# Mixture steps of an early-fusion encoder: source rows in three buffers, one load per pair in place of two

**Trace summary.** One profiled execution on the slowest core, in us unless ns is written; L12 is line 12 of the kernel. 1 busy time (PEld: TensorE's weight loads), 2 busy tenths in 40 slices (PEclk: granted clock), 3 DMA queues, 4 the chain that ended last, 5 costly groups with the idle time before them and its releaser, 6 DMA issues.

```text
span 3266.7 us, 62293 instructions
## 1 busy us (share of the span) xinstructions
PE 2740.3 (84%) x21021; PEld 1912.3 (59%) x21021; DVE 2344.5 (72%) x5883; ACT 1638.1 (50%) x5659; POOL 768.8 (24%) x871
## 2 busy tenths in 40 slices
PE   3759999999999999859999999999999998798700
PEld 2435666666666666536666666666666666577500
DVE  3548888888888888827777777777777776666644
ACT  2328787778777777713343344444433343255400
POOL 0000000000000000013333443333333332376500
PEclk9869999999999999969999999999999998699855
DMA  7110110011001100044444445445445444366676
GB/s 199 44 33 14 35 31 27 27 33 33 27 27 30 35 27 27 23 133 139 140 155 148 146 140 154 149 154 156 150 150 154 154 153 125 100 196 188 202 246 229
DMA packets 251493, 353.58 MB, mean 108 GB/s; under 512 B 34791, under 2 KB 218258, under 8 KB 246826
## 3 DMA queue, kind: packets, MB, share of 16 engines
q1 hardware_dynamic: 220970, 289.80, 29.2%
q0 software_dynamic: 27072, 57.96, 5.8%
q10 hardware_dynamic: 3136, 1.84, 0.3%
HBM read 193.42 MB, written 160.25 MB: 108 GB/s over the span
## 4 chain that ended last, share of the span: by engine, by line
PE 23%; DMA 12%; DVE 8%; issue 7%; POOL 4%; ACT 1%; SPq 1%; DVEq 0%; POOLq 0%
PE wide L1865 7%; DMA out<-arena 3%; DMA expert_queries<-arena 3%; PE bank_p L1872 3%; PE bank_c L1872 3%; PE wide L1912 2%; DMA arena<-expert_queries,qidx 2%; POOL arena L775 2%; PE wide L1901 2%; POOL token_rows L796 1%; DMA token_rows<-arena 1%; DVE arena L1439 1%; DVE arena L1338 1%; PE bank_h L1919 1%; DVE arena L1437 1%
## 5 line engine op out<-in xcount | busy, mean ns | idle before, releaser
L877 ACT ACTIVATE arena<-arena 128x165 f32<-128x165 f32 x1536 | 646.0, 425 | 125.1 <-DVE arena L1246 125.1
L1240 DVE TENSOR_TENSOR arena<-wide,decay 128x990 f32<-128x990 f32 x256 | 302.9, 1183 | 102.0 <-PE wide L1712 102.0
L1865 PE MATMUL wide<-ow,arena 128*110 128x256 f32 x1536 | 349.4, 385 | 7.3 <-DVE arena L1439 5.8
L1865 PEld LDWEIGHTS wide<-ow,arena 128*110 128x110 f32 x1536 | 266.8, 177 | 78.3 <-DVE arena L1439 17.7
L1246 DVE TENSOR_REDUCE arena<-arena 128x6 f32<-128x990 f32 x256 | 300.4, 1173 | 0.1
L725 POOL COPY arena<-arena 128x192 f32<-128x192 f32 x128 | 40.9, 350 | 1075.7 <-DVE arena L1262 1075.7
L877 ACT ACTIVATION_READ_ACCUMULATOR arena<-arena 128x1 f32 x1536 | 292.0, 190 | 0.0
L775 POOL DMA_INDIRECT arena<-expert_queries,qidx x192 | 205.3, 1069 | 135.8 <-DMA expert_queries<-arena 86.8
L1257 DVE COPY arena<-bank_h 128x384 f32<-128x384 f32 (+1 forms) x384 | 210.1, 547 | 1.8 <-PE bank_h L1734 1.6
L752 POOL DMA_INDIRECT routed_rows<-xnf,rows_u x192 | 192.4, 1002 | 61.8 <-issue 56.1
L796 POOL DMA_INDIRECT token_rows<-arena x180 | 176.8, 982 | 93.1 <-issue 51.6
(11 more groups left out here) (265 smaller groups left out, 6230.5 us busy)
## 6 DMA issues: line engine op xcount, KB each, us to landing
expert_queries<-arena SPq DMA_DIRECT2D x96, 440.0 KB
masks<-onehot_rows SPq DMA_DIRECT2D x32, 1320.0 KB, 8.2
rel_span<-arena SPq DMA_DIRECT2D x64, 493.5 KB, 3.9
arena<-routed_rows SPq DMA_DIRECT2D x180, 128.5 KB
arena<-h_rows SPq DMA_DIRECT2D x64, 330.0 KB
arena<-token_rows SPq DMA_DIRECT2D x64, 330.0 KB
h_rows<-arena SPq DMA_DIRECT2D x32, 330.0 KB
arena<-rel_span SPq DMA_DIRECT2D x128, 82.5 KB
```

The costliest lines, as they stand in the source:

```text
L877: last = nc.scalar.activation(row, row, ACT.Exp, bias=lmax[:, place, 3 * (j % 2) + s:3 * (j % 2) + s + 1], scale=1.0, accum_out=sums[:, s, ...
L1240: nc.vector.tensor_tensor(lsc[:, place].rearrange("p s (h k) -> p h s k", h=2), both, same, ALU.mult).then_inc(ls_taken, 1)
L1865: i = mm(ACC[j // 2][0:TT, (j % 2) * D:(j % 2 + 1) * D], lhs(j), rhs, start=seq_start and j != 1, stop=last_, skip_group_check=True)
```

**Timings so far.**

| what | value |
|---|---|
| time, median of 3 runs | 3266.55 us (3266.47 to 3272.86) |
| profiled execution: its time / its span | 3268.49 us / 3266.7 us |
| TensorE matmul busy over the span | 2740.3 us (84%) |
| VectorE busy over the span | 2344.5 us (72%) |
| stretch 2000 to 2700 us (mixture steps): TensorE, VectorE busy | 671.24, 532.56 of 700 us |
| the same stretch: granted clock, DMA share, rate | 0.98, 0.49, 152 GB/s |
| loads of source rows in the mixture steps | 64 of 330.0 KB |
| query stores in the mixture steps | 96 of 440.0 KB |

**Task.**

```python
def _L0_ffn_ref(src, ...):
    res = src
    xn = _layer_norm(src, ln1_w, ln1_b)
    x = res + _moa(xn, ...)              # 8 attention experts, 2 for each row
    res = x
    xn = _layer_norm(x, ln2_w, ln2_b)
    return res + _moe_ffn(xn, ...)       # 16 feed-forward experts, 2 for each row

h = _L0_tok_ref(x, ...)
h = jnp.concatenate([h, txt], axis=1)
h = h + _L0_attn_ref(_layernorm(h, axis=-1), ...)
h = h + _L0_ffn_ref(_layernorm(h, axis=-1), ...)
return h
```

**Change tried.** The source rows get a third buffer, chosen by n % 3 instead of n % 2, in the place that `hr` had, so that all other tiles keep their addresses. The load into `hr` and its semaphore are gone: the residual reads the rows of pair n from `hm`, where they were loaded two steps before. The load of `hm` for pair n+2 no longer waits for `src_ready`; it stands behind the wait for `resid_ready` that the store ahead of it has.

```diff
-        hm = within("late", [TT, 2, 3, D])
-        hr = within("late", [TT, 3, D])
+        hm = within("late", [TT, 3, 3, D])
...
-        hm_in = [sem(f"hm_in{b}") for b in range(2)]
-        hr_in = sem("hr_in")
+        hm_in = [sem(f"hm_in{b}") for b in range(3)]
...
                 if late:
                     sp.wait_ge(resid_ready, at(sp, n * 1))
                     sp.dma_start(resid_dram[...], resid[:, :, :]).then_inc(stored, 16)
-                if now:
-                    sp.dma_start(hr, h1_dram[bass.ds(n * PAIR, PAIR), :]...).then_inc(hr_in, 16)
                 if ahead2:
-                    if k is None or k >= 0:
-                        sp.wait_ge(src_ready, at(sp, n + 1))
-                    sp.dma_start(hm[:, par], h1_dram[bass.ds(n * PAIR + 2 * PAIR, PAIR), :]...).then_inc(hm_in[par], 16)
+                    b = (n + 2) % 3
+                    sp.dma_start(hm[:, b], h1_dram[bass.ds(n * PAIR + 2 * PAIR, PAIR), :]...).then_inc(hm_in[b], 16)
...
-                        last = nc.scalar.activation(xn[:, j, :], hm[:, par, j, :], ...)
+                        last = nc.scalar.activation(xn[:, j, :], hm[:, (n + 2) % 3, j, :], ...)
...
-                        last = nc.scalar.activation(src[:, par, j, :], hm[:, par, j, :], ...)
+                        last = nc.scalar.activation(src[:, par, j, :], hm[:, (n + 2) % 3, j, :], ...)
...
-                dve.wait_ge(hm_in[par], at(dve, n * 8 + 16 - 8 * par))
+                dve.wait_ge(hm_in[n % 3], 16 * (n // 3 + 1))
                 for j in range(3):
-                    link(nc.vector.bn_stats(stA[:, j, :], hm[:, par, j, :]))
+                    link(nc.vector.bn_stats(stA[:, j, :], hm[:, n % 3, j, :]))
...
-                dve.wait_ge(hr_in, at(dve, n * 16 + 16))
+                dve.wait_ge(src_ready, n + 1)
...
-                nc.vector.tensor_tensor(resid[:], x2[:], hr, ALU.add).then_inc(resid_ready, 1)
+                nc.vector.tensor_tensor(resid[:], x2[:], hm[:, n % 3], ALU.add).then_inc(resid_ready, 1)
```

More of the change, by code:

```diff
@@ L602, in mixture_step @@
                     sp.dma_start(resid_dram[bass.ds(n * PAIR - PAIR, PAIR), :].rearrange("(c p) d -> p c d", p=TT), resid[:, :, :]).then_inc(stored, 16)
-                if now:
-                    sp.dma_start(hr, h1_dram[bass.ds(n * PAIR, PAIR), :].rearrange("(c p) d -> p c d", p=TT)).then_inc(hr_in, 16)
                 if ahead2:
-                    if k is None or k >= 0:
-                        sp.wait_ge(src_ready, at(sp, n + 1))
-                    sp.dma_start(hm[:, par], h1_dram[bass.ds(n * PAIR + 2 * PAIR, PAIR), :].rearrange("(c p) d -> p c d", p=TT)).then_inc(hm_in[par], 16)
+                    b = (n + 2) % 3
+                    sp.dma_start(hm[:, b], h1_dram[bass.ds(n * PAIR + 2 * PAIR, PAIR), :].rearrange("(c p) d -> p c d", p=TT)).then_inc(hm_in[b], 16)
                 if ahead:
@@ L1017, in mixture_step @@
                     for j in range(3):
-                        last = nc.scalar.activation(xn[:, j, :], hm[:, par, j, :], ACT.Identity, bias=nbA[:, 1, j:j + 1], scale=rsA[:, 1, j:j + 1])
+                        last = nc.scalar.activation(xn[:, j, :], hm[:, (n + 2) % 3, j, :], ACT.Identity, bias=nbA[:, 1, j:j + 1], scale=rsA[:, 1, j:j + 1])
                     last.then_inc(xn_ready, 1)
@@ L1025, in mixture_step @@
                     for j in range(3):
-                        last = nc.scalar.activation(src[:, par, j, :], hm[:, par, j, :], ACT.Identity, bias=nbA[:, 0, j:j + 1], scale=rsA[:, 0, j:j + 1])
+                        last = nc.scalar.activation(src[:, par, j, :], hm[:, (n + 2) % 3, j, :], ACT.Identity, bias=nbA[:, 0, j:j + 1], scale=rsA[:, 0, j:j + 1])
                     last.then_inc(src_ready, 1)
```

**Estimate beforehand.** The prediction took the link from query store through gather to TensorE as the bound: 0.4 to 0.5 us saved in each of 23 steps, about 10 us, giving 3256.5 us, between 3243 and 3269.

**Effect.** The edit saved 0.58% of the run time.

The kernel with the change takes 3251.36 us, against 3267.57 us for the kernel before (medians of 8 runs each): ratio 0.9942, 95% interval [0.9923, 0.9961], so 0.6% faster. The spans of the two profiled executions differ by 18.9 us (3266.7 and 3247.8).

What follows compares the result with a forecast made beforehand.

Steps and rivals of the forecast that it cites:

- the link: Mixture steps, middle of the chain: query tile finished, its store lands in 4.81 us, GpSimd gathers, TensorE turns the gathered rows.
- The size of the shift: Query stores, behind the removed 330 KB load: worth about 1.25 us of transfer, so they land 0.5 to 1.2 us earlier.
- How the gain is spread: TensorE's waits for gathered rows: 23 of about 1 us, about half to go, 0.4 to 0.5 us in each step.
- The ceiling: TensorE's wait for gathered rows, 27.1 us less a single 4.4 us wait: at most 22.7 us over 23 waits.
- The case against: Earlier gathers and stores meet other transfers or a VectorE link; 0.2 us more in 32 steps, 3273 us; slower: chance 0.08.

**Why the prediction was right, and what it mis-sized.**

The forecast was a faster kernel, 3256.5 us; measured were 3251.36 (before 3267.57), a gain of 16.2 us where 10 were forecast. The direction and the link were right for the stated reason; that the size came near is in part luck, as the steps below show.

**Main cause.** The removed 330 KB load stood in SyncE's order just ahead of the stores that carry the queries to memory. GpSimd gathers rows of these in six pieces a step, TensorE's first turn of gathered rows needs the first, third and fifth of them, and at about that time VectorE runs its mask products (attention output times the experts' masks, 1.53 us each). Without the load the stores land earlier, and GpSimd's first gather starts 6.11 us after VectorE's query add instead of 6.49 (mean of 31 steps). With that lead the fifth gather is in more steps issued before VectorE begins the mask products, and the steps in which TensorE waits 1.8 us or more for gathered rows fall from 9 to 3. With the load put back alone, unread, the kernel took 3266.45 us, ratio 1.0 to before. With both loads kept and the second only moved behind later stores it took 3255.33 us, ratio 0.9947 against the change's 0.9942. So the place of the load in the queue made the difference; its bytes in the later place, the third buffer and the dropped wait made none that could be measured. That the long waits carry the time is read from the traces: from one step's query add to the next step's, an ordinary step took 40.94 us before and 40.85 after, one with a long wait 42.2 to 46.3 before (eight) and 41.7 and 42.2 after (two).

**Where the bound was**, said to be the link from query store through gather to TensorE: right. VectorE's work in the mixture steps did not change (986.04 and 985.96 us).

**The size of the shift**, an earlier landing "by some 0.5 to 1.2 us" from 1.25 us of transfer: too large; the gathers start 0.38 us earlier. The DMA engines were busy for 0.77 to 0.82 of the time there, and in one step of the kernel before the load was issued 4.4 us ahead of the first query store:

```profile
2257.95 0.43 SPq L604 DMA_DIRECT2D arena<-h_rows  x1
...
2262.33 9.52 SPq L616 DMA_DIRECT2D expert_queries<-arena  x3
```

So part of it may have been through by then; that this is the reason was not tested.

**How the gain is spread** is the step that failed. The prediction took 22.7 us of TensorE's wait as 23 waits of about 1 us, half of each to be saved, 0.4 to 0.5 us a step. An ordinary step gained 0.09 us. The total of a wait and its count hid two kinds: none to 0.46 us in 22 ordinary steps, and 1.8 to 3.3 us in nine, which make 18.3 of the 22.7 us. The second kind has a cause of its own. In the profiled executions of before, after and six of the experiments' kernels, a step has a long wait exactly when its fifth gather starts more than 0.03 us after VectorE's first mask product, and not otherwise. A gather issue of 0.95 us then takes up to 2.3: in the kernel before all 28 gathers that started 0.05 to 1.3 us behind the product ended 2.35 to 2.39 us after the product's start. In the seventh kernel, with the products held until the gathers were issued, the longest of 192 issues was 1.19 us and no long wait was left; the later products took the gain back, and it took 3263.86 us.

The Trainium skill (SBUF — State Buffer, "Who interferes with whom") says that a VectorE instruction with two inputs in SBUF contends with a GpSimd instruction that reads SBUF, and that the order of issue decides which of them blocks. This trace agrees for the gather: 2.22 us for one that started behind the product, 0.94 for one just ahead of it. It shows no hold the other way: in 24 of 31 steps of the kernel before a gather was being issued when the product began, and the product took 1.53 us all the same. The same section infers that such a VectorE instruction, unlike a copy, leaves descriptor generation alone. A gather's issue also reads its indices from SBUF, and no run here shows which of the two was held.

**The ceiling**, put at TensorE's wait of 22.7 us, was also wrong in kind: a long wait can cost more than its length. After 3.32 us of idling TensorE's granted clock stood at 0.50, 1.2 of 2.4 GHz, for some 6 us. In the 10 us behind the nine waits the mean clock was below 1.00 six times (0.66 to 0.83) and 1.00 three times; why was not traced. The steps with the full clock took 42.2 to 42.4 us, the others 43.2 to 46.3. In the mixture steps of the two profiled executions the wait fell by 12.8 us (27.1 to 14.3), and the same matmuls (a few records are missing) took 11.7 us less, 1267.16 to 1255.47, at a mean clock of 0.97 instead of 0.96:

```profile
1390.00:2757.45 1367.45, 1267.16 (x6665) 905.49 (x6663) 986.04 (x3180) 517.04 (x1339) 488.03 (x494) 0.96 0.48 148
```

```profile
1390.00:2734.15 1344.15, 1255.47 (x6673) 895.44 (x6673) 985.96 (x3181) 517.10 (x1339) 482.93 (x494) 0.97 0.47 143
```

(above before, below after; each stretch ends at the issue of the last but one `resid` store, and TensorE's busy time is the second number). 12.8 and 11.7 make 24.5 us, and the stretch is 23.3 us shorter, more than the ceiling. Of these, 4.4 us went again behind it in this execution (509.3 and 513.7 us, the last 40 us of the mixture steps and the last stage); in the seven kernels of the experiments this end took 506.9 to 515.1 us, so that is not put down to the change.

**Together:** six profiled executions (before; after; load put back; load moved behind later stores; a short and a long memset on GpSimd ahead of the gathers, without the load) have 9, 3, 9, 5, 4 and 8 long waits and spans of 3266.7, 3247.8, 3263.9, 3255.8, 3246.6 and 3263.1 us. A straight line through them has 3.14 us for each long wait; six fewer make 18.8 us, and the two spans differ by 18.9. The points lie up to 3.4 us off the line, so the agreement to 0.1 us is chance, and each count comes from one execution. The kernel whose hold of the products had no effect (10 waits, 3266.0 us) lies 2.8 us below it. The kernels that moved other work, the load beside the last gathers and the products held, don't belong on it.

**Luck in the sum.** The forecast's own terms, 0.4 to 0.5 us in each of 23 steps, did not occur: at 0.09 us a step the even gain would have been about 2 us. The sum came near because two errors ran against each other: the shift and its gain in each ordinary step were put too high, and the six vanished long waits, about 3 us each with the clock, were not in it at that price.

**The case against**, that the shifted steps would meet other transfers: not for this change, but real. With the load moved to where it ran beside the last gathers the kernel took 3307.96 us.

**Still open:** an attempt to bring the old time back by delaying the gathers alone reached only 0.24 us of delay and 3258.71 us, between the two kernels, so that a later start of the gathers by itself brings the whole time back is not shown. And why the lead differs from step to step, so that nine steps and not all meet the product, was not traced.

**What to carry to other kernels.**

Before pricing a transfer that is taken away, look what stands behind it in the same queue: moving it behind the urgent stores may give the same gain. Split a wait's total by step before using its mean; two groups of lengths point to two causes, and a few tenths of lead can decide between them. A wait of the matmul engine is priced with the granted clock of the stretch that follows it, step by step.

**What the hardware showed that was not expected.**

- A gather issue on GpSimd that started while VectorE's 1.53 us product of two SBUF operands ran took up to 2.3 us, against 0.95, and ended 2.35 to 2.39 us after the product's start whenever it began; nothing of this shows in VectorE's row, which stays 1.53 us.
- Of nearly equal waits of TensorE, 1.81 to 1.91 us, five were followed by a lower granted clock and three were not.
- A memset of 0.42 us between a wait for a store and the first gather cost next to nothing (first gather at 6.18 us, without it 6.11): about 0.8 us passed there in any case.
- A bare semaphore increment of GpSimd behind an indirect gather arrived before the gather had been issued; one tied to a memset behind it did not.
